# A relation bias added by one product a chunk instead of by two extra rows of every product

### What does this kernel compute?

```python
h = jnp.maximum(_layernorm(x, axis=-1), 0.0)
xs = h[src]
for r in range(NUM_REL):                      # 4
    w_r = jnp.where(edge_type == r, edge_weight, 0.0)
    total_msg = total_msg + (xs @ W_rel[r] + b_rel[r]) * w_r[:, None]
agg = jax.ops.segment_sum(total_msg, dst, num_segments=n)
deg = jax.ops.segment_sum(edge_weight, dst, num_segments=n)
agg = agg / jnp.maximum(deg, 1.0)[:, None]
y = h @ W_self + b_self + agg
x1 = _layer_norm(h + y, ln1_g, ln1_b)
ffn = gelu(x1 @ W_ffn1 + b_ffn1) @ W_ffn2 + b_ffn2
out = x + _layer_norm(x1 + ffn, ln2_g, ln2_b)
```

### Which lines change?

The bias rows in T and the four transfers that fill them go, with their semaphore and the tile `brel_low`; the aggregation products take 125 rows. The bias is loaded three times, into rows 0, 32 and 64 of one tile (twelve transfers instead of four): rows 0 to 19 and 32 to 51 hold its high part, rows 64 to 83 its low part. The sums of a chunk are sent to the same rows: high, low and again high (three transfers instead of two). `biases` replaces `degrees`: it multiplies the 84 rows of sums by the bias, into the bank of the chunk, and then by a column of ones that is zero from row 64 on, for the degree. The short hunks that only drop the semaphore, change a shape or rename the call are left out here.

```diff
@@ -76,9 +76,8 @@
     UB = 6
     WARM = [10, 3]
 
-    KT = SUMS + 1
-
-    SUM_ROWS = [0, 32]
+    SUM_ROWS = [0, 32, 64]
+    BK = SUM_ROWS[-1] + TR
 
     base = nc.sbuf_base + (-nc.sbuf_base) % 64
 
@@ -106,8 +105,7 @@
     gkeys = sb("gkeys", [P, TR, BW], F16, 189.75)
     ghot = sb("ghot", [P, P], F16, 190.75)
     gw = sb("gw", [P, 2, P], F16, 191)
-    brel = sb("brel", [2 * TR, D], F32R, 200)
-    brel_low = sb("brel_low", [2 * TR, D], F32R, 191.5)
+    brel = sb("brel", [P, D], F32R, 200)
     ident = sb("ident", [P, P], F32, 202.5)
     ones = sb("ones", [P, P], F32, 203)
     small = sb("small", [P, 192], F32, 203.5)
@@ -370,7 +367,7 @@
                 sp.wait_ge(A_b, group_of(c, NG - 1))
                 if c >= 2:
                     sp.wait_ge(agg_ps, c - 1)
-                for row, half in zip(SUM_ROWS, (0, 1)):
+                for row, half in zip(SUM_ROWS, (0, 1, 0)):
                     sp.dma_start(f32(sums[row:row + TR, c % 2, :]),
                                  f32(AT[c % 2][half][SUMS:SUMS + 1, :, :])).then_inc(sums_in[c % 2], 16)
 
@@ -393,16 +390,12 @@
             with nc.allow_non_contiguous_dma("bias by partition"):
                 sp.dma_start(bf1, b1.rearrange("(f p) -> p f", p=P)).then_inc(consts_in, 16)
             sp.wait_ge(blk_iotas, 3)
-            for r in range(R):
-                sp.dma_start(brel_raw[r * NT:(r + 1) * NT, :], b_rel[r:r + 1, :].broadcast_to([NT, D])).then_inc(brel_in, 16)
+            for row in SUM_ROWS:
+                for r in range(R):
+                    sp.dma_start(brel_raw[row + r * NT:row + (r + 1) * NT, :],
+                                 b_rel[r:r + 1, :].broadcast_to([NT, D])).then_inc(brel_in, 16)
             for u in range(STAGES, U_REL):
                 load(u)
-                if u == U_REL - 1:
-                    sp.wait_ge(brel_lo, 1)
-                    for T, b in ((T_hi, brel), (T_lo, brel_low)):
-                        for row, q in ((SUMS, 0), (SUMS - 1, TR)):
-                            sp.dma_start(f32(T[row:row + 1, :, :, :].rearrange("p r s d -> p (r s) d")),
-                                         f32(b[q:q + TR, :])).then_inc(T_bias, 16)
             sums_by_relation(0)
             for u in range(U_REL, U_REL + STAGES):
                 load(u)
@@ -531,7 +524,7 @@
                     unit_read(act, U_REL - 2)
                 if n >= 2 and g == 0:
                     act.wait_ge(agg_ps, n - 1)
-                    act.wait_ge(sums_in[n % 2], 32 * (n // 2))
+                    act.wait_ge(sums_in[n % 2], 48 * (n // 2))
                 i0, nb = GROUPS[g][0], len(GROUPS[g])
                 a.copy(AT[n % 2][0][:, :, i0 * BW:(i0 + nb) * BW].rearrange("p q (i d) -> p i q d", i=nb),
                        A_banks(g)[:, :, 0:TR * BW].rearrange("p i (q d) -> p i q d", q=TR)).then_inc(A_a, 1)
@@ -563,8 +556,8 @@
             act.wait_ge(scale_in, 1)
             a.mul(DF[0:TN, 2, 0:EW], raw[0:TN, 3, :].bitcast(F32), scale[0:TN]).then_inc(w_high_in, 1)
             high_part(3)
-            act.wait_ge(brel_in, 16 * R)
-            a.copy(brel[:, :], brel_raw[:, :]).then_inc(brel_hi, 1)
+            act.wait_ge(brel_in, 16 * len(SUM_ROWS) * R)
+            a.copy(brel[0:BK, :], brel_raw[0:BK, :]).then_inc(brel_hi, 1)
             high_part(4)
             act.wait_ge(picked, 1)
             a.copy(pairs[0:EK, 2, :, :], WH_ps.unsqueeze(2).broadcast_to([EK, NS, 2])).then_inc(w_pairs, 1)
@@ -647,7 +640,8 @@
                                 f32(hT_all[:, :, 0, :, c, :]), ALU.subtract).then_inc(hT_b, 1)
 
             link(v.memset(small[:, 0:45], 0.0))
-            v.memset(f32(sum_ones[:, :]), 1.0)
+            v.memset(f32(sum_ones[0:SUM_ROWS[2], :]), 1.0)
+            v.memset(f32(sum_ones[SUM_ROWS[2]:P, :]), 0.0)
 
             row_mean(0)
             row_mean(1)
@@ -861,7 +855,8 @@
             v.scalar_tensor_tensor(out=f_i32[:, 0:1], in0=vdiff, scalar=0.0, in1=COUNT[:, 1:2], op0=ALU.max,
                                    op1=ALU.add).then_inc(regs_in, 1)
             dve.wait_ge(brel_hi, 1)
-            v.tensor_tensor(brel_low[:, :], brel_raw[:, :], f32(brel[:, :]), ALU.subtract).then_inc(brel_lo, 1)
+            v.tensor_tensor(brel[SUM_ROWS[2]:BK, :], brel_raw[SUM_ROWS[2]:BK, :], f32(brel[SUM_ROWS[2]:BK, :]),
+                            ALU.subtract).then_inc(brel_lo, 1)
             for t in range(NT):
                 T_low(0, t)
             dve.wait_ge(regs_in, 1)
@@ -1140,17 +1135,15 @@
                 o = agg_bank(c)[0:TN]
                 for q in pairs:
                     r, s = q // NT, q % NT
-                    if q == 0 and c == 0:
-                        pe.wait_ge(T_bias, 16 * 4)
                     if q == 0:
                         pe.wait_ge(A_a, group_of(c, NG - 1))
                         if c >= 2:
                             pe.wait_ge(agg_ev, c - 1)
                     if c == 0 and s == 0:
                         pe.wait_ge(T_b, max(NT * (R - 1) + 2, NT * (r + 1)))
-                    w = AT[c % 2][0][0:KT, q, :]
-                    mm(o, w, T_hi[0:KT, r, s, :], q == 0)
-                    mm(o, w, T_lo[0:KT, r, s, :], False)
+                    w = AT[c % 2][0][0:TN, q, :]
+                    mm(o, w, T_hi[0:TN, r, s, :], q == 0)
+                    mm(o, w, T_lo[0:TN, r, s, :], False)
 
             def aggregate_lo(c, pairs):
                 o = agg_bank(c)[0:TN]
@@ -1158,14 +1151,18 @@
                     r, s = q // NT, q % NT
                     if q == 0:
                         pe.wait_ge(A_b, group_of(c, NG - 1))
-                    i = mm(o, AT[c % 2][1][0:KT, q, :], T_hi[0:KT, r, s, :], False, q == TR - 1)
+                    i = mm(o, AT[c % 2][1][0:TN, q, :], T_hi[0:TN, r, s, :], False, q == TR - 1)
                 return i
 
-            def degrees(c):
-                pe.wait_ge(sums_in[c % 2], 32 * (c // 2 + 1))
+            def biases(c):
+                if c == 0:
+                    pe.wait_ge(brel_lo, 1)
+                pe.wait_ge(sums_in[c % 2], 48 * (c // 2 + 1))
                 if c >= 1:
                     pe.wait_ge(deg_ev, c)
-                mm(DEG[0:TN, 0:2], sums[:, c % 2, :], sum_ones[:, :], True, True).then_inc(deg_ps, 1)
+                w = sums[0:BK, c % 2, :]
+                mm(agg_bank(c)[0:TN], w, brel[0:BK, :], False)
+                mm(DEG[0:TN, 0:2], w, sum_ones[0:BK, :], True, True).then_inc(deg_ps, 1)
 
             def cols_of(t, k, c0, n):
                 return t[:, k, :, :].rearrange("p c m -> p (c m)")[:, c0:c0 + n]
```

More of the change, by code:

```diff
@@ L130, in gnn_layer @@
     order = sb("order", [P, EC], F32, 57.25)
-    brel_raw = sb("brel_raw", [2 * TR, D], F32, 58)
+    brel_raw = sb("brel_raw", [P, D], F32, 58)
     x1T_hi = sb("x1T_hi", [P, KD, NT, TP], F32R, 80)
@@ L232, in gnn_layer @@
         brel_lo = sem("brel_lo")
-        T_bias = sem("T_bias")
         xpad = sem("xpad")
@@ L1272, in stages @@
                     aggregate_hi(c, range(12, TR))
-                    degrees(c)
+                    biases(c)
                     aggregate_lo(c, range(0, 6))
```

### What does the profiler show before the change?

How to read it: one execution, slowest core, us unless ns; L and a number is a source line. 1 busy time by engine, 2 the same in 40 slices (tenths; PEclk the granted TensorE clock), 3 DMA queues, 4 the chain that set the end, 5 groups by cost and what they waited for, 6 DMA issues and landing times.

```text
span 238.2 us, 4079 instructions
## 1 busy us (share of the span) xinstructions
PE 229.5 (96%) x1686; PEld 190.6 (80%) x1686; DVE 180.9 (76%) x338; ACT 65.5 (27%) x87; POOL 16.6 (7%) x36
## 2 busy tenths in 40 slices
PE   7899999999999999999999999999999999999990
PEld 7588787877877787888878887888899999888790
DVE  3869769799996877878899798929539789755564
ACT  4752424245153043102102202403315543100000
POOL 8020000000000000000020020002000000011111
PEclk9999999999999999999999999999999999999998
DMA  6879510216105200000000000004700870001211
GB/s 180 239 204 209 166 64 2 94 11 190 8 2 181 88 0 3 0 6 1 3 3 3 0 6 0 3 3 111 241 3 0 226 212 0 1 3 56 61 56 43
DMA packets 10283, 15.98 MB, mean 67 GB/s; under 512 B 2797, under 2 KB 3547, under 8 KB 10261
## 3 DMA queue, kind: packets, MB, share of 16 engines
q1 hardware_dynamic: 10078, 15.52, 23.5%
q10 hardware_dynamic: 182, 0.16, 0.3%
HBM read 14.13 MB, written 1.28 MB: 65 GB/s over the span
## 4 chain that ended last, share of the span: by engine, by line
PE 83%; DVE 8%; issue 3%; DMA 2%; SPq 1%; POOL 0%; DVEq 0%; ACT 0%; POOLq 0%
PE ps L1031 82%; DMA stage<-in_L_gnn_W_self 2%; DVE eqp L731 1%; DVE T_lo L803 1%; PE ps L1134 1%; DVE kw L743 1%; PE ps L1038 1%; SPq L360 1%; DVE wring L632 0%; DVE keq L738 0%; POOL small L482 0%; DVE pairs L719 0%; DVE pairs L716 0%; DVE pairs L722 0%; DVE small L1015 0%
## 5 line engine op out<-in xcount | busy, mean ns | idle before, releaser
L1031 PE MATMUL ps<-wring,hT 128*125 128x512 f32 x300 | 73.2, 399 | 0.6 <-ACT wring L508 0.3
L1031 PEld LDWEIGHTS ps<-wring,hT 128*125 128x125 f32 x300 | 54.5, 186 | 14.1 <-ACT wring L508 0.6
L1031 PE MATMUL ps<-T_hi,AT_hi 127*125 127x512 f32 x100 | 40.0, 400 | 0.0
L1031 PE MATMUL ps<-T_lo,AT_hi 127*125 127x512 f32 x100 | 39.5, 395 | 0.0
L731 DVE TENSOR_TENSOR eqp<-iota_p,pairs 128x1638 f16<-128x1638 f16 x25 | 25.2, 1006 | 7.4 <-PE ps L1031 5.6
L1031 PE MATMUL ps<-T_hi,AT_lo 127*125 127x512 f32 x100 | 25.9, 403 | 0.0
L536 ACT CAST AT_hi<-ps 128x1500 fp32r<-128x1500 f32 (+1 forms) x10 | 12.4, 1235 | 47.2 <-PE ps L1031 47.2
L1031 PEld LDWEIGHTS ps<-kw,eqp 128*128 128x128 f16 x650 | 19.0, 97 | 5.6 <-issue 4.9
L1031 PEld LDWEIGHTS ps<-T_lo,AT_hi 127*125 127x125 f32 x100 | 18.6, 186 | 4.4
L1031 PEld LDWEIGHTS ps<-T_hi,AT_hi 127*125 127x125 f32 x100 | 18.5, 185 | 4.3
L1031 PE MATMUL ps<-kw,eqp 128*128 128x40 f16 (+1 forms) x650 | 21.0, 190 | 0.5 <-DVE kw L743 0.5
(11 more groups left out here) (126 smaller groups left out, 274.2 us busy)
## 6 DMA issues: line engine op xcount, KB each, us to landing
stage<-in_L_gnn_W_rel SPq DMA_DIRECT2D x8, 512.0 KB, 4.9
stage<-in_L_gnn_W_ffn SPq DMA_DIRECT2D x8, 512.0 KB, 3.9
x<-in_x SPq DMA_DIRECT2D x5, 224.0 KB
x_again<-in_x SPq DMA_DIRECT2D x5, 224.0 KB
out<-ybuf SPq DMA_DIRECT2D x4, 224.0 KB
stage<-in_L_gnn_W_self SPq DMA_DIRECT2D x2, 256.0 KB, 5.5
stage<-in_L_gnn_W_self SPq DMA_DIRECT2D x1, 512.0 KB, 7.1
g_bc<-in_L_gnn_ln_g SPq DMA_DIRECT2D x2, 256.0 KB, 6.4
```

What stands on the lines that cost most here:

```text
L1031: return nc.tensor.matmul(o, l, r, start=start, stop=stop, skip_group_check=True)
```

### How long did it take before?

| | before |
|---|---|
| median of 3 runs | 239.91 us (239.51 to 239.97) |
| the profiled execution | 239.97 us |
| its span | 238.2 us |
| TensorE matmul busy | 229.5 us (96%) |
| TensorE weight load busy | 190.6 us (80%) |
| VectorE busy | 180.9 us (76%) |
| ScalarE busy | 65.5 us (27%) |
| GpSimd busy | 16.6 us (7%) |
| share of TensorE in the chain that ended last | 83% |
| granted TensorE clock | 0.996 of full speed |

### What did the forecast say?

The prediction took TensorE to set the end where the change acts: 239.9 us before, plus 1.2 for the five added products, plus 0.5 for the delayed weight load, gives 241.6 us, range 240.8 to 242.8.

### Faster or slower?

Change in run time: +0.53%.

The changed kernel takes 240.91 us (median of 6 runs, 240.87 to 241.05) against 239.92 us before (median of 6), a ratio of 1.0053 (95% interval 1.0041 to 1.0066; here and below the ratio is not simply the quotient of the two medians). One of the six executions of the kernel before was in a slow state, at 255.02 us, and is left out of the ratio. The change makes the kernel slower, by 1.0 us between the medians and by 1.3 us (1.0 to 1.6) by the ratio.

A forecast was written before the change was run, and what follows sets the result against it.

The forecast's parts named there:

- Five products at their step of 0.23 us add 1.2 us, as TensorE never waits in the aggregation: TensorE, aggregation: one more 84x512 product per chunk, five in all, adds 1.2 us, all of it on the path.
- The rows dropped from the other 300 products gain nothing: TensorE, aggregation: going from 127 to 125 rows changes no column count, so nothing is expected from it.
- The dropped row copies and the third transfer of the sums cost and give nothing: Aggregation: TensorE never waited for the four copies into T; sums leave a chunk early, so a third transfer costs nothing.
- The bias loads delay the weights and cost 0.5 us: Start: eight more transfers move the next weight load's issue from 18.74 to about 25.2 us; delay 0 to 1.6, taken as 0.5.
- A delay would reach the end in full, since TensorE already waits 0.50 us for its keys at 50.74 us: From start to branch: VectorE is busy and TensorE already waits for keys, so the 0.5 us delay reaches the end whole.

### Why was the prediction right in its direction and too high by 0.7 us?

The main cause of the slowdown is the five added bias products of 84x512 on TensorE, which is all but never idle in the aggregation. Without them (the bias left out of the sum), the rest of the change in place, the kernel takes 239.91 us against 240.09 us before (ratio 1.0001, 0.9986 to 1.0016). Put alone into the old kernel, over 84 rows, they raise 239.92 us to 241.14 us (ratio 1.0043, 1.0026 to 1.0060). Issued twice in each chunk, they give a ratio to the kernel before of 1.0089 (242.12 us), against 1.0053 (240.91 us) for once.

The prediction was 241.6 us: 239.9 for the kernel before, 1.2 for the five products, 0.5 for a delay at the start. The delay was not there, and about 0.17 us of the products' cost was hidden; these two make up the 0.7 us. Its steps, one by one:

- **Five products at their step of 0.23 us add 1.2 us, as TensorE never waits in the aggregation: right in the step, slightly high in the sum.** A product lasts 0.39 us by its row, but the next one starts 0.23 us after it, and the step is what counts. Each chunk has a 2-column product for the degree, right behind the bias product, and its starts mark the chunks. From the first to the second their distance grew from 17.93 to 18.16 us, by just one step; from the first to the last it grew by 0.80 us (69.25 to 70.05 us) and not by 0.92, since between the third and the fourth it grew by 0.05 only. There one group of 52 key products went from 1.76 to 1.59 us: some 0.17 us of waiting for VectorE's keys, as the times read, had stood in it, which the added products now fill. Five steps less this wait are 1.0 us, where 1.0 us (medians) to 1.3 us (ratio) was measured. The page "TensorE: Matmul & The Clock Gate" of the Trainium skill, section "Back-to-back issue gap", gives 518 cycles, about 216 ns at full clock, as the spacing of isolated products of 512 columns, and about 131 ns as the sustained one in a stream of weight loads and products. The step of 0.23 us here, at a granted clock of 1.00, is some 7% above the first and far above the second, and the measurement decides.
- **The rows dropped from the other 300 products gain nothing: right.** They last 400, 395 and 404 ns with 125 rows, against 400, 395 and 403 with 127. So the bias had ridden along free of charge, and the change replaced free rows by products that are paid for.
- **The dropped row copies and the third transfer of the sums cost and give nothing: right.** TensorE waited for neither before nor after, and the kernel without the products matches the old one.
- **The bias loads delay the weights and cost 0.5 us: wrong.** This is the step that failed, twice over. Twelve small transfers stand ahead of the weight loads on one queue instead of four. The forecast multiplied the 0.81 us that each of four transfers took to issue; twelve took 0.49 us each, so the weight load went out at 21.95 us and not at 25.2. And the later issue was given back: the cast that waits for the load began at 25.50 us against 25.37. The time from issue to cast shrank from 6.6 to 3.6 us, while the added transfers bring only 8 x 10 KB. With the twelve loads alone put into the old kernel, that kernel took 239.74 us against 240.09 (ratio 0.9991, 0.9977 to 1.0004). That the bytes already queued, and not the moment of issue, set this landing is a reading of these numbers; no run varied those bytes.
- **A delay would reach the end in full, since TensorE already waits 0.50 us for its keys at 50.74 us: not tested, as there was no delay, and that wait was not firm.** VectorE's idle time at its branch, just ahead of those keys, was 1.76 us in the trace before, 1.23 after, and 1.24 to 1.70 in those of the five kernels of the experiments. In the changed kernel's trace it was short and TensorE's wait for the keys was gone. A second scatter is the first weight load: the cast that waits for it began at 8.44 us in the trace before and at 9.40 in that of the kernel without the bias products, whose degree product and traced time lie 1.0 us later as well. So causes are read here from distances inside the aggregation, and times from medians.

### What carries over to other kernels?

Two extra contraction rows in a product that runs anyway cost nothing here (127 rows lasted what 125 did); a product of its own costs a full step of its columns (0.23 us for 512), though it has only 84 rows, and with 40 rows it cost more still. On an engine that hardly waits, count added products by the step between starts and not by their durations, and look for the short waits that they may fill: one of 0.17 us took a seventh off the cost. Before charging a queue's later issue, look at how long the transfer behind it spent between issue and landing: if it was well above the best seen in the trace, as 6.6 us (to the cast that waits for it) was against 3.5, there may be room that swallows the delay, as there seems to have been here.

### What did the runs show of the hardware that was not expected?

A product over 40 rows between products over 127 and 128 rows costs more than one over 84 rows with the same 512 columns. One added to each of the five chunks of the old kernel, the 40-row products cost 3.0 us (ratio 1.0124, 1.0101 to 1.0147), and the 84-row ones 1.0 us by the ratio (1.0043, 1.0026 to 1.0060); per chunk the aggregation grew by 0.58 us and by 0.20 us. In the second chunk, from the start of the product before to the start of the aggregation product that follows the degree product, it takes 0.87 us with 40 rows and 0.50 with 84. In the trace of the kernel with 40 rows, the weight loads of the 40-row product, and of the one after it, started only with their own products instead of a step ahead, with 0.37 and 0.25 us of idle time on the load path before them. The products themselves lengthened too, from 0.39 to 0.50 us, and the 2-column one from 0.17 to 0.27.

The page "TensorEngine Tiling (Array Packing)" of the Trainium skill, section "Key Properties", says that changing the tiling mode drains TensorE; its section "Available Configurations" lists modes of 128, 64 and 32 rows. If 40 rows count as the 64-row mode and 84 as the 128-row one, that would be a drain on the way in and one on the way out, which agrees with the two late loads. That the mode was switched is not shown by any row here, and no row count between 40 and 84 was tried.
